# Masked attention over 4,096 nodes on one core: key loads, banks of the value products and one block of row statistics are moved

**Profiler page.** One profiled execution on the slowest core, in us unless ns is written; L12 is line 12 of the kernel. 1 busy time (PEld: TensorE's weight loads), 2 busy tenths in 40 slices (PEclk: granted clock), 3 DMA queues, 4 the chain that ended last, 5 costly groups with the idle time before them and its releaser, 6 DMA issues.

```text
span 1526.8 us, 19347 instructions
## 1 busy us (share of the span) xinstructions
PE 1491.4 (98%) x7254; PEld 724.5 (47%) x7254; DVE 1133.5 (74%) x1915; ACT 697.4 (46%) x869; POOL 116.9 (8%) x103
## 2 busy tenths in 40 slices
PE   7998989999999999999999899999999999999998
PEld 3564544455555454555554344444444444444443
DVE  5666687978878788787877567777777777777774
ACT  2676555554555554445545344333333333333332
POOL 0033000001000010100000000111100001001110
PEclk9999999999999999999999999999999999999999
DMA  9644158577767857696775988666666666667644
GB/s 354 213 179 147 42 144 202 143 196 189 191 150 190 197 142 196 175 207 150 181 190 151 302 239 232 176 176 176 176 176 176 176 172 168 174 169 176 176 124 111
DMA packets 396544, 274.97 MB, mean 180 GB/s; under 512 B 334753, under 2 KB 334753, under 8 KB 396194
## 3 DMA queue, kind: packets, MB, share of 16 engines
q1 hardware_dynamic: 396450, 273.73, 67.8%
HBM read 147.86 MB, written 42.99 MB: 125 GB/s over the span
## 4 chain that ended last, share of the span: by engine, by line
PE 87%; DMA 4%; DVE 4%; ACT 2%; issue 2%; SPq 1%; DVEq 0%; ACTq 0%
PE bank L742 41%; PE bank L684 36%; PE bank L637 5%; PE bank L630 2%; DMA arena<-arena 2%; PE bank L562 1%; DMA arena<-k_scr 1%; PE bank L575 1%; DMA arena<-in_L_gnn_key_dram 1%; SPq L415 1%; DMA arena<-in_L_gnn_Wv_dram 1%; DVE arena L1083 0%; DVE arena L1098 0%; DVE arena L1077 0%; PE bank L592 0%
## 5 line engine op out<-in xcount | busy, mean ns | idle before, releaser
L742 PE MATMUL bank<-arena 128*128 128x512 f16 x3072 | 705.0, 380 | 3.4 <-DMA arena<-arena 3.4
L684 PE MATMUL bank<-arena 128*128 128x512 f16 x2688 | 624.7, 380 | 5.3 <-DMA arena<-k_scr 4.7
L742 PEld LDWEIGHTS bank<-arena 128*128 128x128 f16 x3072 | 300.8, 98 | 367.8 <-DMA arena<-arena 4.4
L684 PEld LDWEIGHTS bank<-arena 128*128 128x128 f16 x2688 | 263.1, 98 | 319.0 <-DMA arena<-k_scr 5.2
L937 ACT ACTIVATE arena<-arena 128x1024 f32<-128x1024 f32 x128 | 135.0, 1054 | 407.3 <-DVE arena L1288 407.3
L945 ACT ACTIVATE arena<-arena,neg_max 128x2048 f32<-128x2048 f32 x64 | 128.0, 2000 | 131.9 <-DVE neg_max L1307 131.9
L1288 DVE SCALAR_TENSOR_TENSOR arena<-arena,c_all 128x1024 f32<-128x1024 f32 x128 | 166.4, 1300 | 19.6 <-DVE arena L1273 3.6
L1300 DVE CUSTOM_DVE_ANT_0 arena<-arena 128x1024 f32<-128x1024 f32 x128 | 158.0, 1235 | 18.4
L1315 DVE SCALAR_TENSOR_TENSOR arena<-arena 128x1024 f16<-128x1024 f32 x128 | 155.7, 1216 | 5.6 <-ACT arena L959 5.6
L1261 DVE SCALAR_TENSOR_TENSOR arena<-bank,inv_qk,arena 128x512 f32<-128x512 f32 x64 | 48.0, 751 | 139.1 <-PE bank L684 139.1
L959 ACT ACTIVATE arena<-arena 128x1024 f16<-128x1024 f32 x128 | 134.1, 1048 | 8.0 <-DMA arena<-arena 7.0
(11 more groups left out here) (163 smaller groups left out, 909.9 us busy)
## 6 DMA issues: line engine op xcount, KB each, us to landing
arena<-in_adj_dram SPq DMA_DIRECT2D x64, 1024.0 KB, 6.2
q_scr<-arena SPq DMA_DIRECT2D x16, 896.0 KB, 6.1
arena<-q_scr SPq DMA_DIRECT2D x16, 896.0 KB, 5.4
arena<-in_L_gnn_value_dram SPq DMA_DIRECT2D x8, 1024.0 KB, 14.5
arena<-in_x_dram SPq DMA_DIRECT2D x16, 512.0 KB, 4.6
arena<-in_L_gnn_key_dram SPq DMA_DIRECT2D x8, 1024.0 KB, 6.7
arena<-in_L_gnn_key_dram SPq DMA_DIRECT2D x32, 256.0 KB, 4.1
o_scr<-arena SPq DMA_DIRECT2D x32, 256.0 KB, 3.0
```

Source lines behind the costliest of these rows:

```text
L684: ins = nc.tensor.matmul(bank[target][:, :], q7[b % 2][:, hq, qo, f * P:(f + 1) * P], k7[u][:, :, ko, hk, f, :], start=(first and i == 0), ...
L742: last = nc.tensor.matmul(bank[O_BANK + r][:, :], pT[j % 2][:, hp, q % 2 * 4 + k, :], v16[:, t, hv, :], start=(t == 0 and i == 0), stop=(t ...
```

**Timings so far.**

- time before, median of 3: 1529.38 us (1528.93 to 1530.53)
- the profiled execution's own time: 1528.58 us
- its span in the trace: 1526.8 us
- TensorE (PE) busy: 1491.4 us, 98%
- VectorE (DVE) busy: 1133.5 us, 74%
- ScalarE (ACT) busy: 697.4 us, 46%
- mean granted TensorE clock: 0.994
- chain that ended last: PE, DMA, DVE, ACT, issue: 87%, 4%, 4%, 2%, 2%

**Computes.**

```python
h = jnp.maximum(_layernorm(x, axis=-1), 0.0)
q = h @ Wq.T + bq
k = key @ Wk.T + bk
v = value @ Wv.T + bv
scores = jnp.einsum('nd,md->nm', q, k) / 64.0          # scale = N ** 0.5
adj_scores = scores * adj
adj_scores = jnp.where(jnp.abs(adj_scores) < 1e-05, -1000000000.0, adj_scores)
prob = softmax(adj_scores, axis=-1)
out = x + jnp.einsum('nm,md->nd', prob, v) @ Wm.T + bm
```

**Change tried.** Three things are moved, and nothing is computed otherwise. In SyncE's list, the key loads of jobs 6 and 7 no longer stand behind the third store of values (`store_v(3)`) and the first adjacency load stands ahead of both; the last store and the second adjacency load come after them. The last eight V products use bank 6, then 7, 7, 5, 7, 5, 7, 5 where they all used bank 7, with waits that fit, and the second query projection waits one V product more. In block 0, the row statistics and scales of the third row pair run in step 1 and not in step 5.

```diff
+        LATE_BANK = (6, 7, 7, 5, 7, 5, 7, 5)
+
         def v_bank(i):
-            return bank[6 + i % 2] if i < V_EARLY else bank[7]
+            return bank[6 + i % 2] if i < V_EARLY else bank[LATE_BANK[i - V_EARLY]]
+
+        def v_bank_free(i):
+
+            return i - 1 if i < V_EARLY else (23, 24, 26, 26, 27, 28, 29, 30)[i - V_EARLY]
...
             for j in range(3, 8):
                 next_kjob(j)
-                if j < 6:
+                if j in (3, 4):
                     store_v(j - 2)
-                else:
-                    u = j - 6
-                    sp.wait_ge(s_ksq, 7 + u)
-                    load_adj(0, u)
+                if j == 5:
+                    sp.wait_ge(s_ksq, 7)
+                    load_adj(0, 0)
+            store_v(3)
+            sp.wait_ge(s_ksq, 8)
+            load_adj(0, 1)
             transpose_h(1)
             load_x(2)
...
-                if i >= V_EARLY:
-                    pe.wait_ge(s_vlo, i)
-                elif i >= 2:
-                    pe.wait_ge(s_vlo, i - 1)
+                if i >= 2:
+                    pe.wait_ge(s_vlo, v_bank_free(i))
+                if v_bank(i) is bank[5] and i >= V_EARLY:
+                    pe.wait_ge(s_q32, DT + 2)
...
                         if step == 1:
                             pe.wait_ge(s_hT, 16 * (B + 2))
                             pe.wait_ge(s_q32, DT * (B + 1))
-                            if B == 0:
-                                pe.wait_ge(s_vlo, V_EARLY)
+                            if B == 1:
+                                pe.wait_ge(s_vlo, NT)
+                        elif B == 0:
+                            pe.wait_ge(s_vlo, V_EARLY + 1)
...
                     if step == 1:
                         if here:
                             row2_right_part(B, 0)
+                        if B == 0:
+                            row_stats(2)
+                            row_scales(2)
...
                         weights(B - 1)
-                        if B < NR - 2:
+                        if 0 < B < NR - 2:
                             row_stats(B + 2)
                             row_scales(B + 2)
```

**After the run.** The kernel now needs 0.67% less time.

| | before | after |
|---|---|---|
| time, median | 1528.93 us (1527.22 to 1530.53) | 1518.2 us (1516.77 to 1519.60) |
| the profiled execution's own time | 1528.58 us | 1517.16 us |
| its span in the trace | 1526.8 us | 1515.4 us |
| PE busy | 1491.4 us | 1488.8 us |
| mean granted TensorE clock | 0.994 | 0.994 |

The ratio is 0.9933 (95% interval 0.9921 to 0.9944), that is 10.2 us less (8.6 to 12.1). One disturbed execution of the changed kernel is left out of its column.

The account below looks back on a forecast made before the run. The prediction took TensorE, busy 98% of the span, as the bound: 4.0 us from key loads plus 3.3 us in block 0 made 7.3 us off 1529.4, so 1522.1 us, range 1519.0 to 1525.8 us.

Parts of the forecast that it names:

- this gap: Prelude, before job 6's keys are turned: largest TensorE gap, 4.69 us, as the key load stood behind the third value store.
- I take off 4.7 us and give back 0.7: Prelude: removing the key wait saves 4.7 us; 0.7 returns because ScalarE and VectorE used that pause to catch up.
- Block 0: Four V products waited 4.5 us in all for the bank VectorE was still reading; 3.3 us of it counted as gain.
- a wait for the turned probabilities: The weighting at 222.59 us already waited for transposed probabilities, so part of the gain in steps 5 to 7 lengthens that wait.
- the key term: Prelude, earlier key loads: 4.0 us off, the 4.7 us wait before job 6's keys less 0.7 given back.
- take most of this away: Block 0: two banks remove most of the 4.5 us that four V products waited for their bank.
- The case that was feared: Step 1 statistics wait for x, TensorE stops every step, adjacency load slows keys: both gains lost, ending near 1530.5 us.

**Why the prediction was right on the cause and short on the size.**

**The main cause.** The prediction was 7.3 us less. The changed kernel takes 10.2 us less (ratio 0.9933, 0.9921 to 0.9944), and the main cause is the order of the key loads: with it alone the kernel took 7.2 us less (5.0 to 9.5), and the prelude, taken here from the first transposes of values to the first score product, was 7.06 us shorter in the trace. Before, the load of job 6's keys left at 126.5 us, behind a store that waited for a later value product, though its buffer was free at 119.5; TensorE stood still for 4.69 us. After, it left at 118 us, and there was no wait. The prediction named this gap, its reason and the landing in time, and all of that came as read.

**The step that failed.** The prediction valued the key loads by the idle time of the one stall alone, less a part: "I take off 4.7 us and give back 0.7", 4.0 us. The term measured 7.1. No pause had to be given back: the waits for VectorE in the later prelude were 0.59 us before and after. And the stall cost more than its idle time:

| where the prelude of the changed kernel is shorter | us |
|---|---|
| job 5: last transposes to the turning of its keys, 1.05 before, 0.44 after | 0.6 |
| job 6: the same, 5.29 before, 0.43 after | 4.9 |
| from the turning of job 6's keys to that of job 7's, 8.52 before, 6.93 after | 1.6 |
| sum | 7.1 |

The first row can't be put down to the change. Job 5's load has the same place in both lists, and its wait comes and goes whatever the order: with the old one five kernels waited 0.45, 0.46, 0.38, 0.33 and 0 us for it, with the new one three waited 0, 0 and 0.85. The stall for job 6 accounts for the other 6.5 us, against the 4.0 of the prediction.

The last 1.6 us are the same matmuls at a lower clock. After 4.6 us without work TensorE's granted clock was 0.70 on average over the next 5.3 us, which is a part of them at 1.2 GHz and the rest at 2.4; the transposes took 1.97 us where they take 1.04, the next product 3.46 where it takes 2.75. That the idleness was the reason, and not the transfers that ran at 413 GB/s beside it, was shown by giving TensorE 20 unneeded matmuls in the wait: the keys came as late, the transfers ran at 410 GB/s, the clock stayed at 1.00, and from the turning of job 6's keys to that of job 7's it took 6.99 us in place of 8.52. The kernel was 3.7 us faster (2.1 to 5.0), more than these 1.5 us explain. The Trainium skill, "TensorE: Matmul & The Clock Gate", section 'Part 1: The HAM clock gate (the "warmup" mystery)', says of this clock that "the default state is throttled, and activity releases the throttle"; this trace agrees, with 0.70 after the stall and 1.00 from 138 us on. The rows at either clock stood in the trace of before, in the same line that gave the 4.69 us: 1.97 us for eight transposes, beside 1.09 for the same group twelve microseconds earlier.

**Block 0.** Its stretch runs from the first score product to the second query projection of block 1. The prediction counted 3.3 us there, from bank waits of 4.5 us, less a part that a wait for the turned probabilities would take back. The direction of this reading was right, the size too high, which hid 1.3 us of what the key term was short of: both changes together made the stretch 2.0 us shorter in the changed kernel and 1.75 us with the old key loads, where the time fell by 1.2 us (2.6 less to 0.2 more). What failed here is the step that the two banks "take most of this away". The waits went (4.5 to 0.2 us), the time didn't: with the banks alone the ratio was 0.9997 (0.9987 to 1.0006), because TensorE, no longer held at the bank, stood 2.02 us for VectorE's sums, 2.36 us for the turned rows of h and 0.82 us for the probabilities. With the statistics alone, in the place where VectorE had nothing to do, the kernel took 2.3 us less (0.8 to 3.8) and the stretch was 1.95 us shorter. So, by the stretches, the banks add next to nothing to the statistics (2.0 us against 1.95). The first thing that ended late was not the probabilities, as the prediction had it, but the turning of h: that wait grew from 1.06 to 2.38 us, and the projection behind it ran 1.67 us longer, with a granted clock of 0.60 over 4 us of it. The turning is issued when VectorE has written h, behind block 0's additions in its list; from the first score product on, this came 3.1 us earlier than before (51.5 against 54.7 us), while TensorE was ready for it 4.5 us earlier. The slow projection was nearly free all the same. With the wait filled by matmuls the clock held, the projection took 2.79 us, and a wait of 0.84 us for the probabilities came in its place: the stretch was 0.3 us shorter, and no gain in time was measured (ratio 0.9937, 0.9920 to 0.9953, against 0.9933). So the turning of the probabilities, which the prediction named, is the next floor, close behind that of h.

**The case that was feared.** The statistics in step 1 would wait for rows of x, hold up VectorE's additions and stop TensorE at every step, and the adjacency load would slow the keys. The statistics did wait, 1.21 us, and the first addition behind them started 3.1 us after its product, where it had been 1.5 before; but the only wait that came of it on TensorE was 0.17 us. The adjacency load of 1 MB ahead of the keys did no harm to job 6's keys, which were turned without a wait.

**The sum.** 7.2 us in the prelude and 2.0 us in block 0 make 9.2 of the measured 10.2 us. The remaining 1.0 us is inside the interval. Run apart, the two parts took 7.2 us (5.0 to 9.5) and 1.2 us less (2.6 less to 0.2 more), together 8.4. The profiled executions differ by 2.2 us more in stretches where nothing was changed, 1.5 us in the first 52 us and 0.7 in the rest; no run isolates that.

**What to carry to other kernels.**

Price a stall of TensorE by the idle time and by the groups right behind it: take their duration against the same group elsewhere, and add the difference. Taking off a wait for a buffer pays only if what the engine needs next comes earlier as well, so before a buffer is doubled, look at what else the busy reader of that buffer holds back; here moving 4.4 us of unrelated work of the reader gave all that two banks and the move gave together. In one in-order list of transfers, a store that waits for a late product belongs behind the loads whose buffers are free already.

**What the runs showed of the hardware.**

The time lost to the clock after a stall isn't fixed by the length of the stall. The wait for the keys of the second half occurs once in each kernel, near 860 us, and is followed by the same 12 matmuls, which take 2.75 us at full clock. In the kernel before:

```profile
868.58 5.00 PE L684 MATMUL bank<-arena 128*128 128x512 f16 x12 [4.66 <-DMA arena<-k_scr]
873.42 2.75 PE L742 MATMUL bank<-arena 128*128 128x512 f16 x12
```

In the changed kernel:

```profile
858.01 4.29 PE L692 MATMUL bank<-arena 128*128 128x512 f16 x12 [4.72 <-DMA arena<-k_scr]
862.14 2.75 PE L750 MATMUL bank<-arena 128*128 128x512 f16 x12
```

With the statistics alone moved:

```profile
866.37 5.30 PE L684 MATMUL bank<-arena 128*128 128x512 f16 x12 [4.86 <-DMA arena<-k_scr]
871.46 3.22 PE L742 MATMUL bank<-arena 128*128 128x512 f16 x12
```

With the key wait filled:

```profile
865.70 4.30 PE L687 MATMUL bank<-arena 128*128 128x512 f16 x12 [3.86 <-DMA arena<-k_scr]
```

Nearly equal waits of 4.66, 4.72 and 4.86 us cost 2.3, 1.5 and 3.0 us behind them. The wait for h is the sharper case: after 2.38 us the projection took 4.46 us in the changed kernel, after 2.36 us it took 2.79 us, full speed, with the banks alone. The stall for job 6's keys shows it on instructions that don't differ: after 4.69 us the product behind took 3.46 us in the kernel before, after 4.71 us it took 4.23 us in the kernel with both changes of block 0 alone, whose prelude is the same. So part of the difference between two kernels, or two executions, is how soon the clock comes back after each stall. The same page and section of the Trainium skill say that the number of slow matmuls at a kernel's start differs between runs of one kernel. The rows here are of stalls inside kernels, one execution each, and agree in kind, with 1.5 to 3.0 us for one and the same group; they don't show what decides it.
